# Expert tiles in one row, shares of three batches and one, single scatters and gathers

### What is the reference?

```python
x = x + layernorm(attn0(layernorm(x)))      # full attention, 16 heads
x = x + layernorm(ffn0(layernorm(x)))       # attention, then 8 experts computed densely
x = x + layernorm(attn1(layernorm(x)))      # causal attention
x = x + layernorm(ffn1(layernorm(x)))       # the layer of the change:

def ffn1(x):                                # x: 4096 x 128
    topk_idx, topk_w = gate(x)              # 4 of 16 experts, from 2 of 4 groups
    combine_w = (one_hot(topk_idx, 16) * topk_w[..., None]).sum(1)
    g = einsum('th,eih->tei', x, gate_proj)             # i = 176
    u = einsum('th,eih->tei', x, up_proj)
    y = einsum('tei,ehi,te->th', silu(g) * u, down_proj, combine_w)
    return y + (silu(x @ shared_gate_w.T) * (x @ shared_up_w.T)) @ shared_down_w.T   # 352 wide
```

### What was edited?

The shares become batches 0 to 2 (111 tiles) and batch 3 (47 tiles), and their tiles run in one row, with five shared chunks ahead of it and three behind. Scatters and gathers become one step for each indirect DMA instead of one for four, with a smaller cost in the simulated order; each gathered tile has a semaphore, and VectorE combines tile by tile. The projection of the last chunk and batch 3's placing wait, in the simulated order, for the first tiles of the row.

```diff
@@ -50,7 +50,7 @@
 HALF = I1 // 2
 CHOSEN = 4
 
-SHARES = ((0, 1), (2, 3))
+SHARES = ((0, 1, 2), (3,))
 CAPS = tuple(len(bs) * SEQ for bs in SHARES)
 SHARE_TILES = tuple((CHOSEN * cap + E1 * (P - 1)) // P for cap in CAPS)
 SHARE_OF = [p for p, bs in enumerate(SHARES) for _ in bs]
@@ -58,7 +58,7 @@
 ZERO_ROWS = 16 * P
 SHARE_ROWS = tuple(-(-(E1 * cap + n * P) // ZERO_ROWS) * ZERO_ROWS for cap, n in zip(CAPS, SHARE_TILES))
 ZEROS = sum(SHARE_ROWS) // ZERO_ROWS
-SHARED_FIRST = ((0, 3), (3, 5), (5, 8))
+SHARED = ((0, 5), (5, CHUNKS))
 XGS, YTS = 6, 4
 LOOK = 2
 ROUTES = ((E0, 2, 1e-8), (E1, CHOSEN, 1e-20))
@@ -196,7 +196,7 @@
     kind = step[0]
     dve = {"N": 7, "P1": 4, "P2": 4, "P3": 4, "P4": 4, "F": 5, "D": 6, "E": 4, "W": 4, "Q": 5, "R": 5, "Y2": 5, "Y3": 5,
            "L": 2, "G": 5, "B": 4, "T": 4, "Y1": 4, "I": 8, "J": 5, "K": 3, "H": 16}
-    pool = {"S": 11 if step[1] < 2 else 22, "VG": 7, "U": 16, "A": 16}
+    pool = {"S": 11 if step[1] < 2 else 22, "VG": 7, "U": 5, "A": 5}
     if kind == "Y2" and step[1] == 1 and step[3] == 0:
         return 16, 0
     if kind in ("N", "P1", "P2", "P3") and step[1] == 2 or kind == "G" and step[3] == 1:
@@ -231,7 +231,7 @@
             parts("Q", a, c)
         add(("N", a, c), (("Q", a, c, 3) if a != 2 else ("Y3", 0, c, 3), 4), *([(("P1", pa, pc), 0)] if prev else []))
         ends = [] if not prev or pa == 3 else [(("P3", pa, pc), 0)]
-        add(("P1", a, c), (("N", a, c), 8), *ends)
+        add(("P1", a, c), (("N", a, c), 8), *([(("T4", 1), 4)] if (a, c) == CHAINS[-1] else []), *ends)
         if a == 3:
             return
         for n in range(LAYERS[a].projections):
@@ -287,12 +287,14 @@
                         add(("T", m, k), (("B", m, k), 6))
                     continue
                 add(("I", 1, b, 0), (("G", 1, b, final), 2))
-                add(("J", 1, b), (("I", 1, b, 0), 6), *([(("K", 1, b - 1), 0)] if b and SHARE_OF[b] > SHARE_OF[b - 1] else []))
+                add(("J", 1, b), (("I", 1, b, 0), 6), *([(("T4", 0), 0)] if b == SHARES[1][0] else []), *([(("K", 1, b - 1), 0)] if b and SHARE_OF[b] > SHARE_OF[b - 1] else []))
                 add(("I", 1, b, 1), (("J", 1, b), 6))
                 for k in range(2, PARTS["I"]):
                     add(("I", 1, b, k), (("I", 1, b, k - 1), 0))
                 for n in range(KT):
-                    add(("U", 1, b, n), (("I", 1, b, PARTS["I"] - 1), 6), *([(("U", 1, b, n - 1), 0)] if n else []))
+                    for k in range(CHOSEN):
+                        former = ("U", 1, b, n, k - 1) if k else ("U", 1, b, n - 1, CHOSEN - 1)
+                        add(("U", 1, b, n, k), (("I", 1, b, PARTS["I"] - 1), 6), *([(former, 0)] if n or k else []))
                 if b == SHARES[SHARE_OF[b]][-1]:
                     add(("H", 1, b), (("J", 1, b), 2))
                     add(("K", 1, b), (("H", 1, b), 24))
@@ -304,10 +306,11 @@
             else:
                 add(("Y1", m, c), (("Y0", m, c), 6))
                 for q in range(CT):
-                    former = ("A", 1, c, q - 1) if q else ("A", 1, c - 1, CT - 1)
-                    add(("A", 1, c, q), (("T4", SHARE_AT[SHARE_OF[c // 2] + 1] - 1), 12), *([(former, 0)] if c or q else []),
-                        *([(("Y2", 1, c - 2, 0), 0)] if c >= 2 else []))
-                add(("Y2", m, c, 0), (("Y1", m, c), 8), (("A", 1, c, CT - 1), 50), *([(("Y2", m, c - 1, 5), 0)] if c else []))
+                    for k in range(CHOSEN):
+                        former = ("A", 1, c, q, k - 1) if k else ("A", 1, c, q - 1, CHOSEN - 1) if q else ("A", 1, c - 1, CT - 1, CHOSEN - 1)
+                        add(("A", 1, c, q, k), (("T4", SHARE_AT[SHARE_OF[c // 2] + 1] - 1), 12), *([(former, 0)] if c or q or k else []),
+                            *([(("Y2", 1, c - 2, 0), 0)] if c >= 2 else []))
+                add(("Y2", m, c, 0), (("Y1", m, c), 8), (("A", 1, c, CT - 1, CHOSEN - 1), 30), *([(("Y2", m, c - 1, 5), 0)] if c else []))
             parts("Y2", m, c)
             if m == 0:
                 add(("Y3", m, c, 0), (("Y2", m, c, 5), 4))
@@ -370,7 +373,7 @@
             free[1] = max(free[1], now) + sum(3 for u in TB.products_at(p, t + 1) if u in TB.diagonal_of)
             background()
             now += 5 if p == 0 else 4
-        for n, (c0, c1) in enumerate(((0, CHUNKS),) if m == 0 else SHARED_FIRST):
+        for n, (c0, c1) in enumerate(((0, CHUNKS),) if m == 0 else SHARED):
             for i in range(NT[m] * c0 - LOOK, NT[m] * c1):
                 if i + LOOK < NT[m] * c1:
                     c = (i + LOOK) // NT[m]
@@ -383,20 +386,20 @@
                 free[0] = max(free[0], now) + 3
                 background()
                 now += 7 if m == 0 else 11
-            if m and n < len(SHARES):
-                t0, t1 = SHARE_AT[n:n + 2]
-                until([(("Y0", 1, c1 - 1), 0), (("K", 1, SHARES[n][-1]), 8)] + [(("U", 1, b, KT - 1), 16) for b in SHARES[n]])
-                for j in range(t0, t0 + XGS):
-                    emit(("T0", j))
-                for i in range(t0 - 3, t1):
-                    for k, j in ((1, i + 3), (2, i + 2), (3, i + 1), (4, i)):
-                        if t0 <= j < t1:
+            if m and n == 0:
+                until([(("Y0", 1, c1 - 1), 0)])
+                for i in range(-3 - XGS, SHARE_AT[-1]):
+                    j = i + 3 + XGS
+                    if j in SHARE_AT[0:-1]:
+                        p = SHARE_AT.index(j)
+                        until([(("K", 1, SHARES[p][-1]), 8)] + [(("U", 1, b, KT - 1, CHOSEN - 1), 16) for b in SHARES[p]])
+                    for k, j in ((1, i + 3), (0, j), (2, i + 2), (3, i + 1), (4, i)):
+                        if 0 <= j < SHARE_AT[-1]:
                             emit((f"T{k}", j))
-                            if k == 1 and j + XGS < t1:
-                                emit(("T0", j + XGS))
-                    free[0] = max(free[0], now) + 3
-                    background()
-                    now += 8
+                    if i >= -3:
+                        free[0] = max(free[0], now) + 3
+                        background()
+                        now += 8
     while queue:
         background()
         now += 1
@@ -538,7 +541,7 @@
         x_turned, xt_copied, gu_done, silu_done, h_done, h_turned, ht_copied, y_done, yt_copied = [
             sem(n) for n in ("x_turned", "xt_copied", "gate_up_done", "silu_done", "expert_hidden", "hidden_turned",
                              "hidden_copied", "expert_down_done", "expert_out_copied")]
-        gathered = [sem(f"gathered{c}") for c in range(CHUNKS)]
+        gathered = [[sem(f"gathered{k}_{q}") for q in range(CT)] for k in range(2)]
         combined = sem("combined")
         consts_set = sem("consts_set")
         stored = [sem(f"rows_stored{a}") for a in range(len(LAYERS))]
@@ -762,26 +765,24 @@
                                                   channel_multiplier=-1, compare_op=ALU.is_ge, fill=0.0)
                     last.then_inc(masked, 1)
 
-            def scatter(b, n):
-
-                p, t = SHARE_OF[b], b * KT + n
-                if n == 0:
+            def scatter(b, n, k):
+
+                t = b * KT + n
+                if n == 0 and k == 0:
                     pool.wait_ge(index_set, b + 1)
-                for k in range(CHOSEN):
-                    pool.indirect_dma_start(XS[p][:, :], bass.IndirectOffsetOnAxis(IDX[:, t, k:k + 1], 0), XN3[:, t, :], None)\
-                        .then_inc(scattered[b], 16)
-
-            def gather(c, q):
+                pool.indirect_dma_start(XS[SHARE_OF[b]][:, :], bass.IndirectOffsetOnAxis(IDX[:, t, k:k + 1], 0), XN3[:, t, :], None)\
+                    .then_inc(scattered[b], 16)
+
+            def gather(c, q, k):
 
                 p, t = SHARE_OF[c // 2], c * CT + q
-                if q == 0:
+                if q == 0 and k == 0:
                     if c >= 2:
                         pool.wait_ge(combined, c - 1)
-                    for k in range(YTS):
-                        pool.wait_ge(ys_out[k], 16 * len(range(k, SHARE_AT[p + 1], YTS)))
-                for k in range(CHOSEN):
-                    pool.indirect_dma_start(GA[c % 2][:, q, k, :], None, XS[p][:, :], bass.IndirectOffsetOnAxis(IDX[:, t, k:k + 1], 0))\
-                        .then_inc(gathered[c], 16)
+                    for n in range(YTS):
+                        pool.wait_ge(ys_out[n], 16 * len(range(n, SHARE_AT[p + 1], YTS)))
+                pool.indirect_dma_start(GA[c % 2][:, q, k, :], None, XS[p][:, :], bass.IndirectOffsetOnAxis(IDX[:, t, k:k + 1], 0))\
+                    .then_inc(gathered[c % 2][q], 16)
 
             def zero(n):
                 p, n = (0, n) if n < SHARE_ROWS[0] // ZERO_ROWS else (1, n - SHARE_ROWS[0] // ZERO_ROWS)
@@ -813,9 +814,9 @@
                     if step[2] == PHASES[1][0] - SLOTS[2]:
                         pool.wait_ge(zeroed, 16 * ZEROS)
                 if kind == "U":
```

(28 more changed lines are left out.)

### What did one profiled run look like?

How to read it: one execution, slowest core, us unless ns; L and a number is a source line. 1 busy time by engine, 2 the same in 40 slices (tenths; PEclk the granted TensorE clock), 3 DMA queues, 4 the chain that set the end, 5 groups by cost and what they waited for, 6 DMA issues and landing times.

```text
span 2124.9 us, 34523 instructions
## 1 busy us (share of the span) xinstructions
PE 1764.1 (83%) x11590; PEld 650.8 (31%) x11590; DVE 906.3 (43%) x3060; ACT 1486.4 (70%) x1735; POOL 568.7 (27%) x683
## 2 busy tenths in 40 slices
PE   4888898888988888888999996987787789968950
PEld 1222222221222122122443442232222356545620
DVE  4244434222202020111677775466474574366445
ACT  3998999999999999998454446987786144423410
POOL 2231312112100000000014233434636164272065
PEclk9999999999999999999999997999898799988985
DMA  4443444444311011010013123323241133232211
GB/s 112 160 155 117 152 157 136 154 147 132 120 31 31 24 31 27 27 31 2 0 40 119 45 71 109 106 86 101 75 158 38 40 107 111 70 109 82 80 54 52
DMA packets 145236, 180.69 MB, mean 85 GB/s; under 512 B 18971, under 2 KB 118683, under 8 KB 139163
## 3 DMA queue, kind: packets, MB, share of 16 engines
q1 hardware_dynamic: 130771, 116.93, 19.0%
q0 software_dynamic: 14240, 60.84, 8.0%
HBM read 79.27 MB, written 98.44 MB: 84 GB/s over the span
## 4 chain that ended last, share of the span: by engine, by line
PE 40%; ACT 23%; issue 14%; DVE 12%; POOL 8%; DMA 1%; SPq 0%; DVEq 0%; POOLq 0%; ACTq 0%
ACT PR L828 22%; PE PS L1022 10%; PE PS L1088 5%; PE PS L1066 5%; PE PS L1002 4%; PE PS L1036 4%; POOL PR L783 3%; PE PS L1105 3%; POOL expert_rows L771 2%; POOL WT L783 2%; PE PS L942 2%; PE PS L1153 2%; PE PS L1095 1%; POOL PR L761 1%; DVE PR L1671 1%
## 5 line engine op out<-in xcount | busy, mean ns | idle before, releaser
L828 ACT ACTIVATE PR<-PS 128x1536 f32<-128x1536 f32 (+1 forms) x972 | 1196.0, 1401 | 110.6 <-PE PS L1002 109.7
L1022 PE MATMUL PS<-PR,VG 128*32 128x512 f32 (+3 forms) x5632 | 720.5, 591 | 51.9 <-POOL PR L761 37.5
L1002 PE MATMUL PS<-QG,KG 32*128 32x512 bf16 (+4 forms) x2816 | 376.4, 377 | 124.8 <-ACT PR L828 105.2
L1002 PEld LDWEIGHTS PS<-QG,KG 32*128 32x128 bf16 (+1 forms) x2816 | 94.8, 92 | 669.9 <-ACT PR L828 542.2
L1320 DVE COPY OSB<-PS 128x512 f32<-128x512 f32 x32 | 22.1, 691 | 447.4 <-PE PS L1022 447.3
L1022 PEld LDWEIGHTS PS<-PR,VG 128*32 128x32 f32 x5632 | 118.5, 109 | 241.0 <-issue 189.8
L717 POOL MEMSET VG<- 128x1024 f32 x37 | 35.2, 951 | 514.5 <-PE PS L1022 514.5
L1066 PE MATMUL PS<-PR,MW 128*128 128x512 f32 x304 | 157.7, 602 | 14.7 <-DVE PR L1671 14.7
L895 ACT ACTIVATE PR<-PS,b 128x512 f32<-128x512 f32 x128 | 87.5, 686 | 115.5 <-PE PS L1036 115.5
L1088 PE MATMUL PS<-MW,KG 128*128 x316 | 139.7, 525 | 12.8 <-DVE KG L1656 4.1
L742 POOL TENSOR_TENSOR SQ<-QKF 128x512 bf16<-128x512 f32 (+1 forms) x22 | 29.8, 1353 | 446.4 <-issue 216.3
(11 more groups left out here) (213 smaller groups left out, 1855.6 us busy)
## 6 DMA issues: line engine op xcount, KB each, us to landing
expert_rows<-WT POOLq DMA_DIRECT2D x42, 1024.0 KB, 5.7
KG<-k_rows SPq DMA_DIRECT2D x64, 256.0 KB, 3.2
KG<-k_rows SPq DMA_DIRECT2D x32, 512.0 KB, 3.8
KG<-expert_rows SPq DMA_DIRECT2D x158, 64.0 KB
expert_rows<-KG SPq DMA_DIRECT2D x158, 64.0 KB
QG<-q_rows SPq DMA_DIRECT2D x64, 128.0 KB, 3.5
QG<-q_rows SPq DMA_DIRECT2D x32, 256.0 KB, 4.6
q_rows<-PT SPq DMA_DIRECT2D x16, 192.0 KB, 2.9
```

The source lines that it names most:

```text
L828: act.activation(PR[:, at:at + n, :], PS[:, bank:bank + n, :], ACT.Exp, scale=LAYERS[a].scale).then_inc(exped, 1)
L1002: last = pe.matmul(PS[:, slot(e) + n, col:col + CHUNK - off], KG[k][r0:r0 + rows, h // L.hps, kt * P:(kt + 1) * P], QG[k][r0:r0 + rows, h ...
L1022: last = pe.matmul(PS[32 * h:32 * h + 32, ACC, off:CHUNK], VG[:, v, kt, h, :], PR[:, (TB.at[u] + h) % RINGS[a], col:col + CHUNK - off], st ...
```

### What were the times without the change?

| | us |
|---|---|
| Time, median of 3 runs | 2124.4 (2122.34 to 2125.73) |
| Profiled execution, its own time | 2126.62 |
| Its span in the trace | 2124.9 |
| Mean granted TensorE clock | 0.946 of full speed |

### Did it help?

Faster: a run takes 1.0% less time than it did.

The changed kernel takes 2102.62 us, median of 4 runs (2101.17 to 2107.67), against 2125.07 us before (2122.34 to 2127.66, 4 runs): a ratio of 0.9899, 95% interval 0.9877 to 0.992. That is 3.4 us under the forecast of 2106. The agreement is luck: it hides errors that cancel, as the traces show.

What follows compares the result with a forecast made beforehand. After the third attention TensorE's expert tiles, then GpSimd's scatters and gathers, were taken to bound the kernel. First tile at 1735 plus 111 tiles gives 1929; 1929 + 2 + 161 + 14 is 2106 us, between 2080 and 2134.

Steps and rivals of the forecast that it cites:

- a gain of some microseconds that I leave in the range: In batch 3's causal attention: single scatters may let masks through sooner, gaining some microseconds, not counted in the sum.
- a first tile that waits for batch 2's scatters: After the third attention: scatters begin about 1695, 32 take 41 us, so the first tile starts about 1735 instead of 1703.
- The first share: Expert tiles of the larger share: from 1735, 111 tiles at 1.75 us end about 1929; gathers can start once they are stored.
- GpSimd's 128 gathers: After the first share: 128 gathers at 1.26 us, 161 us, the longest chain; TensorE's 110 to 150 us stays just inside.
- The end from the last gather's start: Kernel's end: 16 us before the change, some 3 us less by combining each tile as it lands; 14 in the sum.
- a smaller last share pays for a later first tile: Behind the last tiles: only 32 gathers, about 41 us, need them instead of 64, about 80 us, against the later first tile.

### Why the prediction came out near, and where it was wrong

The number came out near by luck: the main cause of the 22 us is not what the prediction built its sum on. The scatters of batches 0 and 1 are issued by GpSimd during the causal attention, where the same engine also applies the causal masks. In steps of four, the fixed order of steps puts up to twelve scatters, 15 us, ahead of a mask that TensorE waits for. As single steps, given more time in the simulated order, they let more masks between them, and at most eight stand in a row: the attention went from 368.1 to 339.9 us. The kernel before with only this part of the change took 2102.49 us, the same as the whole change (2102.62 us); the change with its scatters back in fours took 2128.83 us, slower than the kernel before.

- The forecast named this effect, as "a gain of some microseconds that I leave in the range". This term was mis-sized: it measured 28 us, and 31 with single scatters alone. The trace before held the evidence, since TensorE's products and weight loads in this attention sat 72 us before masks, with runs of eight and of twelve scatters right ahead of them in the chain of waits. With these scatters moved behind the attention it took 333.2 us, so 35 us were to be had.
- The forecast of a first tile that waits for batch 2's scatters was right in mechanism: the last of them started at 1704.1, and the first tile's product ran at 1712.5 (forecast 1735). It came earlier only because the attention ended 33 us earlier (28 us shorter, and a start 4.5 us earlier). In the run with scatters in fours, where the attention ended at 1652, it came at 1745, 10 us later than forecast. There the indices of batch 2 came at 1698.6, not about 1695, and 7 us lay between the last scatter's end and the first product. The forecast's own terms, 1695 and 41 us of scatters, already make 1736, so its 1735 left nothing for landing and loading.
- The first share was forecast at 194 us for 111 tiles, with the first gather 2 us behind. From the first tile's product to the first gather 201 us passed in the change, and 204 with scatters in fours.
- GpSimd's 128 gathers were forecast as the longest chain from there, 161 us without a wait, with TensorE's tiles and shared chunks just inside. From the first's start to the last's they took 173 us in the change: about 1.28 us each (0.98 busy, 0.30 between them), and 9.4 us in which GpSimd waited for VectorE to combine the chunk two before. Of these, 8.0 us come ahead of the last 32 gathers: VectorE began that combining only at 2039.5, behind its part of the last chunks' shared products, which TensorE ran until 2038. So TensorE and VectorE, not GpSimd, were on the chain that ended last up to there, and the term put this wait at nothing. With scatters in fours the gathers took 171 us, 7.6 of them such waits.
- The end from the last gather's start, forecast at 14 us, took 13 in both.

With scatters in fours these misses are 10, 8 and 10 us, less 1 at the end: the 27 us by which that run's span, 2133.3 us, exceeds the sum of 2106. In the change the attention's earlier end hides them: the first tile comes 22 us before its forecast, and 5, 12 and less 1 us behind it leave a span of 2099.4 us, 7 under the sum. The part that the prediction argued, the new shares, brought no gain: the step that fails is that a smaller last share pays for a later first tile. Put back to two and two, with all else of the change kept, the kernel took 2087.65 us, 15 us less. With two and two the first tile starts at 1685 instead of 1712, and the last store comes 18 us sooner. The bare end after the last store is only 6 us longer (96.5 against 90.3 us), since with three and one GpSimd still has the first share's gathers to do when the last tile is stored, then the wait of 8.0 us, and then those of batch 3. All else behind the scatters (the row of tiles, single gathers, combining by tile, the later placing of the last share's batches) is worth 15 us by the same runs (2102.49 with single scatters alone, 2087.65 with these added at the old shares); the new shares take these 15 us away again.

The profile's interval for such a scatter must be read for what it is. In these traces a scatter keeps GpSimd for 0.97 us and lands 2.2 us after issue (median, before and after). The Trainium skill, Perfetto Trace Analysis, section "DMA Instruction — SWDGE (GPSIMD)", says that the reported interval is the generating of descriptors by GpSimd's cores and not the movement of data; the trace agrees in that the landing comes later. It is this busy time on the engine, with the 0.30 us after it, that masks queue behind.

With single scatters alone the part behind the attention is 7 us longer than before (481.5 against 474.2 us). The traces place it ahead of the first tile: from the attention's last product to the first tile's 60.7 us pass, against 52.6. In the chain of waits VectorE's routing arithmetic for another batch fills 15 us (1652.5 to 1667.5) between the last chunk's normalised rows and the router's product, against 7 us before (1687.8 to 1694.7). That this order of VectorE's steps is the cause is read from the chain; no run isolates it. Left open, too, is how much of the attention's shortening is due to other steps of the list that move with the scatters: with the other steps in the same order but for three places, single scatters at 4 units, at 5 units and none at all gave 353.9, 337.5 and 333.2 us, so up to 21 of the 35 us are the scatters' place alone.

### What carries over to other kernels?

Where an engine that issues indirect DMAs also does work that another engine waits for, read what stands right ahead of that work in the chain of waits: here 64 scatters of 1.28 us each, 82 us in all, cost the attention up to 35 us, on an engine that is busy a quarter of the span. Split the DMAs into steps of the list and give them more room in it, so that the other work comes between them: here each of the two alone gave about half of the 22 us. When a share is made smaller to shorten the end, count what the same engine still owes to the larger share, and what the larger share's later start costs.

### What was not expected of the hardware?

That the wait for batch 2's rows would show in TensorE's clock behind it. In the windows view of the changed kernel (window, length, busy time of TensorE, its weight loads, VectorE, ScalarE and GpSimd, granted clock, DMA share, GB/s) TensorE is busy 25 of the 60 us around the wait, and the mean granted clock is 0.65, between its levels of 2.4 GHz (1.00) and 1.2 GHz (0.50):

```profile
1660.00:1720.00 60.00, 25.14 (x82) 14.01 (x83) 13.94 (x38) 7.24 (x19) 30.67 (x32) 0.65 0.14 46
1690.00:1712.00 22.00, 0.71 (x2) 0.36 (x2) 0.00 (x0) 0.28 (x1) 12.44 (x13) 0.50 0.14 48
1712.00:1715.00 3.00, 2.73 (x6) 1.43 (x6) 0.34 (x1) 0.77 (x3) 0.00 (x0) 0.50 0.22 65
```

In the 22 us ahead of the first tile TensorE was busy 0.71 us, and the granted clock was 0.50; it was still 0.50 in the first 3 us of the tiles and 1.00 from 1718 to 1725. The two products of an expert tile (L1088) took 1.53 us for the first tile and 0.85 us at 1717.9 in the chain of waits. The kernel before shows the same behind its own gap: a clock of 0.50 from 1703 to 1706, and 1.53 us for its first tile.

With shares of two and two TensorE was busy 48 us in the window from 1660 to 1720, at a clock of 0.88, and the first tile's products took 0.85 us.
